# Last group's r, k and v products in 512 columns, two scatter semaphores, GpSimd's last additions and the first x stage reordered

## The diff under test

There are four parts. (1) In the last group r, k and v are computed a channel chunk at a time for both batch rows (512 columns), and VectorE's and ScalarE's work on them goes by chunk too, in the layout that the other groups use. (2) The scatters of units 0 to 7 count on one semaphore and those of units 8 to 15 on another; both are waited for where one was. (3) GpSimd first waits for the norm's scales, then does the first half of its first addition, the low parts of the attention, and the other additions. (4) In the first group the transposes of x come before the second pair of LoRA products on TensorE, VectorE norms three of four tiles instead of two, and the first scan matrix is made after the low parts of x and of the second weight.

```diff
+EARLY_UNITS = range(8)
+EARLY_PIECES = sum(len(UNIT_TILES[u]) for u in EARLY_UNITS)
...
-            sp.wait_ge(made_stored, 16 * PIECES)
+            sp.wait_ge(early_stored, 16 * EARLY_PIECES)
+            sp.wait_ge(late_stored, 16 * (PIECES - EARLY_PIECES))
...
-                                                 made[u][:, i, :], None).then_inc(made_stored, 16)
+                                                 made[u][:, i, :], None)\
+                        .then_inc(early_stored if u in EARLY_UNITS else late_stored, 16)
...
-            pool.wait_ge(made_stored, 16 * PIECES)
+            pool.wait_ge(early_stored, 16 * EARLY_PIECES)
+            pool.wait_ge(late_stored, 16 * (PIECES - EARLY_PIECES))
             for g in range(JOINS):
                 join(g)
-            for half in range(2):
-                add_first(half)
+            pool.wait_ge(gain_ready, GROUPS)
+            add_first(0)
             att_low(LAST)
-            for half in range(2):
-                add_second(half)
+            add_second(0)
+            add_first(1)
+            add_second(1)
...
+                            elif g == 0 and t == 2:
+                                pe.wait_ge(xn_third_ready, 1)
...
-            def project_rkv_half(g, h):
-                cols = half_cols(h)
-                for name, bank in (("r", GU[2 * h]), ("k", GU[2 * h + 1]), ("v", DN[h])):
-                    if name == "v" and h == 0:
+            def project_rkv_late(g, c):
+                for name, bank in (("r", GU[2 * c]), ("k", GU[2 * c + 1]), ("v", DN[c])):
+                    if name == "v" and c == 0:
                         router_end(M0, 1, g)
                     if name == "v":
-                        pe.wait_ge(unit_evicted, WIDE_UNITS.stop - 1 + h)
-                    for c in range(KC):
-                        ins = passes(bank[:, half_cols(c)], [(w_at(w_hi, name, k, slice(c * P, (c + 1) * P)),
-                                                              w_at(w_lo, name, k, slice(c * P, (c + 1) * P)),
-                                                              yT_hi[:, k, cols], yT_lo[:, k, cols])
-                                                             for k in range(KC)])
-                    ins.then_inc(rkv_ps, 1)
+                        pe.wait_ge(unit_evicted, WIDE_UNITS.stop - 1 + c)
+                    passes(bank[:, :], [(w_at(w_hi, name, k, slice(c * P, (c + 1) * P)),
+                                         w_at(w_lo, name, k, slice(c * P, (c + 1) * P)),
+                                         yT_hi[:, k, :], yT_lo[:, k, :]) for k in range(KC)])\
+                        .then_inc(rkv_ps, 1)
...
             lora_pair(0, 2)
-            lora_pair(1, 3)
             pe.wait_ge(const_made, 5)
             transpose_x(0)
+            lora_pair(1, 3)
             first_product(0)
...
-                for t in (2, 3):
+                for t in (2, 3) if g else (3,):
...
-                for t in range(2):
+                for t in range(2 if g else 3):
...
             vector_low(0)
             split_routers()
-            make_scan_matrix((0,))
             x_low(0)
             vector_low(1)
+            make_scan_matrix((0,))
             mid_mul(0, 0, [0])
...
-                    attention_half_start(g, 0)
+                    attention_start(g, 0)
                     gates_end(g)
-                    attention_half_start(g, 1)
+                    attention_start(g, 1)
                     unit_low(10)
                     place_one()
-                    attention_half_scan(g, 0)
+                    attention_scan(g, 0)
                     unit_low(11)
-                    attention_half_end(g, 0)
+                    attention_gate(g, 0)
                     unit_low(12)
-                    attention_half_scan(g, 1)
+                    attention_scan(g, 1)
```

More of the change, by code:

```diff
@@ L196, in build @@
         att = ln[:, :, :].rearrange("p (c b) t -> p c b t", c=KC)
-        att_late = ln[:, :, :].rearrange("p (b c) t -> p c b t", c=KC)
         stats0 = sb("stats0", [P, TILES, 6])
@@ L260, in build @@
         xn_act_ready = sem("xn_act_ready")
+        xn_third_ready = sem("xn_third_ready")
         beta_loaded = sem("beta_loaded")
@@ L358, in build @@
         unit_evicted = sem("unit_evicted")
-        made_stored = sem("made_stored")
+        early_stored = sem("early_stored")
+        late_stored = sem("late_stored")
         joined = [sem(f"joined{g}") for g in range(JOINS)]
@@ L383, in norm_source @@
             return rows[g % 2] if g < 2 else ln
-        def half_cols(h):
-            return slice(h * TIME, (h + 1) * TIME)
         def per_batch(a):
             return a.rearrange("p (b t) -> p b t", b=GB)
-        def att_of(g):
-            return att if g < LAST else att_late
         def att_hi_of(g):
@@ L620, in att_low @@
                     pool.wait_ge(att_hi_ready, at(g, KC, c + 1))
-                    nc.gpsimd.tensor_tensor(per_batch(att_lo_of(g)[:, c, :]), att_of(g)[:, c, :, :],
+                    nc.gpsimd.tensor_tensor(per_batch(att_lo_of(g)[:, c, :]), att[:, c, :, :],
                                             per_batch(att_hi_of(g)[:, c, :]).bitcast(F32), ALU.subtract)\
@@ L1069, in group @@
                     logits(g)
-                    project_rkv_half(g, 0)
+                    project_rkv_late(g, 0)
                     unit_transpose(9)
-                    project_rkv_half(g, 1)
+                    project_rkv_late(g, 1)
                     pe.wait_ge(logit1_read, at(g, 1, 1))
@@ L1166, in x_norm @@
                 act.wait_ge(x_shift_ready, at(g, 1, 1))
-                for t in (2, 3):
+                for t in (2, 3) if g else (3,):
                     nc.scalar.activation(ln[:, t, :], norm_source(g)[:, t, :], ACT.Identity, scale=rstd0[:, t:t + 1],
-                                         bias=shift0[:, t:t + 1]).then_inc(xn_act_ready, 1)
+                                         bias=shift0[:, t:t + 1]).then_inc(xn_act_ready, 1 if g else 2)
             act.wait_ge(small_loaded, 16)
@@ L1227, in att_norm @@
                 for b in range(GB):
-                    nc.scalar.activation(att_of(g)[:, c, b, :], att_of(g)[:, c, b, :], ACT.Identity,
+                    nc.scalar.activation(att[:, c, b, :], att[:, c, b, :], ACT.Identity,
                                          scale=gain_g[:, c, b:b + 1], bias=shift_g[:, c, b:b + 1])\
@@ L1233, in att_high @@
                 act.wait_ge(normed, at(g, 4, GB * (c + 1)))
-                copy(per_batch(att_hi_of(g)[:, c, :]), att_of(g)[:, c, :, :]).then_inc(att_hi_ready, 1)
+                copy(per_batch(att_hi_of(g)[:, c, :]), att[:, c, :, :]).then_inc(att_hi_ready, 1)
             def unit_high(u):
@@ L1406, in x_norm @@
                     .then_inc(x_shift_ready, 1)
-                for t in range(2):
+                for t in range(2 if g else 3):
                     v.tensor_scalar(ln[:, t, :], norm_source(g)[:, t, :], mv0[:, t, 0:1], rstd0[:, t:t + 1],
-                                    ALU.subtract, ALU.mult).then_inc(xn_ready, 1)
+                                    ALU.subtract, ALU.mult).then_inc(xn_ready if t < 2 else xn_third_ready, 1)
             def x_low(g):
@@ L1529, in down_add @@
                         ins.then_inc(down_added, 1)
[L1532 to L1555, removed]
             def y_add(g, h):
@@ L1678, in attention_start, with attention_scan @@
                                 DN[c][:, :].rearrange("p (b t) -> p b t", b=GB), ALU.mult).then_inc(v_used, 1)
-            def attention_end(g, c):
+            def attention_scan(g, c):
                 dve.wait_ge(v_used, at(g, KC, c + 1))
@@ L1685, in attention_end, with attention_gate @@
                 back(ins)
+            def attention_gate(g, c):
                 dve.wait_ge(r_ready, at(g, KC, c + 1))
@@ L1693, in attention_end @@
                 back(ins)
+            def attention_end(g, c):
+                attention_scan(g, c)
+                attention_gate(g, c)
             def moments_start(g):
@@ L1910, in group @@
                     unit_low(9)
-                    attention_half_start(g, 0)
+                    attention_start(g, 0)
                     gates_end(g)
-                    attention_half_start(g, 1)
+                    attention_start(g, 1)
                     unit_low(10)
                     place_one()
-                    attention_half_scan(g, 0)
+                    attention_scan(g, 0)
                     unit_low(11)
-                    attention_half_end(g, 0)
+                    attention_gate(g, 0)
                     unit_low(12)
-                    attention_half_scan(g, 1)
+                    attention_scan(g, 1)
                     pair_add(g, 0)
                     unit_low(13)
-                    attention_half_end(g, 1)
+                    attention_gate(g, 1)
                     pair_add(g, 1)
```

## The computation

```python
xn = layernorm(x)
# layer 0: z = xn @ W.T, h = z + sum_k eta_k * scan(lam_k, z), layernorm(h); and 8 gated experts
x = x + L0_attn(xn) + L0_ffn(xn)       # experts 0 and 1 with low-rank (LoRA) additions to their weights
xn = layernorm(x)
# layer 1, attention
r = sigmoid(xn @ Wr.T); k = xn @ Wk.T; v = xn @ Wv.T
scale = sigmoid(decay) ** pos          # cut
out = r * cumsum(k * v / clip(scale, 1e-10), time) * scale
normed = (out - mean(out, (time, channel))) * rsqrt(var + 1e-5)    # per batch row
normed = normed * gn_weight + gn_bias
# layer 1, experts: the best 2 of 8 for each token
x = x + normed @ Wo.T + sum_top2(gate_e * (xn @ We + b_e))
```

## The kernel as it stood

| | us |
|---|---|
| median of 3 runs | 425.53 |
| lowest, highest | 425.26, 425.53 |
| span of the profiled execution | 425.3 |
| TensorE busy | 413.8 (97%) |
| VectorE busy | 344.0 (81%) |
| ScalarE busy | 182.6 (43%) |
| GpSimd busy | 168.9 (40%) |

### Profiler output for the unedited kernel

The page is one execution under the profiler, slowest core; times in us unless marked ns, Lnnn a source line. Parts: engine busy times, 40 slices in busy tenths (PEclk is TensorE's granted clock), DMA queues, the critical chain, the costliest instruction groups (busy, mean ns, idle before and its releaser), DMA issues.

```text
span 425.3 us, 7364 instructions
## 1 busy us (share of the span) xinstructions
PE 413.8 (97%) x2456; PEld 360.6 (85%) x2456; DVE 344.0 (81%) x1073; ACT 182.6 (43%) x358; POOL 168.9 (40%) x196
## 2 busy tenths in 40 slices
PE   8999999999999999999999999999999999999992
PEld 6688888978889988878889989788889888999872
DVE  6799998898997678989966888899779666668785
ACT  4745454443263536342536143524462253524130
POOL 1556369642136102510154716010720064455662
PEclk9999999999999999999999999999999999999998
DMA  8992699970771220000021300000202933522278
GB/s 275 414 317 97 192 277 279 280 192 0 105 132 64 83 68 0 2 0 2 12 88 42 108 2 0 2 2 0 88 13 72 262 124 117 150 74 88 76 217 289
DMA packets 32453, 48.97 MB, mean 115 GB/s; under 512 B 2728, under 2 KB 26560, under 8 KB 31904
## 3 DMA queue, kind: packets, MB, share of 16 engines
q1 hardware_dynamic: 26128, 36.27, 28.0%
q0 software_dynamic: 5296, 11.42, 10.5%
q10 hardware_dynamic: 992, 0.81, 0.6%
HBM read 24.83 MB, written 23.66 MB: 114 GB/s over the span
## 4 chain that ended last, share of the span: by engine, by line
PE 81%; DVE 9%; DMA 4%; issue 2%; POOL 1%; ACT 1%; DVEq 0%; SPq 0%; POOLq 0%
PE D L740 25%; PE G L740 21%; PE U L740 21%; PE M L740 8%; DMA fetched<-returned 3%; PE D L771 1%; DVE mid_lo L1388 1%; PE M L890 1%; DVE mid L1511 1%; DVE rows L1525 1%; DVE carry_gain L1762 1%; PE M L865 1%; DMA rows<-x 1%; DVE gamma L1764 1%; PE M L763 1%
## 5 line engine op out<-in xcount | busy, mean ns | idle before, releaser
L740 PE MATMUL D<-w_hi,mid_hi 128*128 128x256 f32 x260 | 74.2, 285 | 0.2 <-DVE rows L1525 0.2
L740 PE MATMUL D<-w_hi,mid_lo 128*128 128x256 f32 x260 | 73.5, 283 | 0.0
L740 PE MATMUL D<-w_lo,mid_hi 128*128 128x256 f32 x260 | 73.5, 283 | 0.0
L1131 ACT ACTIVATE mid<-G 128x512 f32<-128x512 f32 x64 | 38.0, 596 | 69.7 <-PE G L740 44.3
L1511 DVE TENSOR_TENSOR mid<-mid,U 128x512 f32<-128x512 f32 x64 | 43.0, 684 | 22.7 <-PE U L740 10.2
L1525 DVE SCALAR_TENSOR_TENSOR rows<-D,weight,rows 128x256 f32<-128x256 f32 x128 | 54.0, 476 | 8.8 <-remote 6.3
L566 POOL TENSOR_TENSOR w_lo<-w_raw,w_hi 128x512 fp32r<-128x512 f32 x35 | 50.3, 1469 | 23.0 <-ACT w_hi L1098 12.2
L1098 ACT ACTIVATE mid_hi<-mid 128x512 fp32r<-128x512 f32 x64 | 39.9, 631 | 38.8 <-DVE mid L1511 37.0
L1388 DVE TENSOR_TENSOR mid_lo<-mid,mid_hi 128x512 fp32r<-128x512 f32 x64 | 49.4, 793 | 4.6 <-ACT mid_hi L1098 3.3
L740 PEld LDWEIGHTS D<-w_hi,mid_hi 128*128 128x128 f32 x260 | 49.7, 191 | 2.1 <-issue 1.3
L740 PE MATMUL G<-xT_hi,w_hi 128*128 128x512 f32 x126 | 50.2, 398 | 0.3 <-POOL w_lo L566 0.3
(11 more groups left out here) (360 smaller groups left out, 939.3 us busy)
## 6 DMA issues: line engine op xcount, KB each, us to landing
sorted_rows<-weighted SPq DMA_DIRECT2D x8, 1542.0 KB, 19.3
stage<-sorted_rows SPq DMA_DIRECT2D x31, 128.5 KB, 2.5
w_raw<-weights SPq DMA_DIRECT2D x2, 1280.0 KB, 14.9
w_raw<-weights SPq DMA_DIRECT2D x2, 1024.0 KB, 23.8
w_raw<-opposite POOLq DMA_DIRECT2D x2, 1024.0 KB
fetched<-returned SPq DMA_DIRECT2D x4, 512.0 KB, 7.2
rows<-x SPq DMA_DIRECT2D x7, 256.0 KB, 3.3
w_raw<-weights SPq DMA_DIRECT2D x2, 768.0 KB, 8.7
```

The source lines that it names most:

```text
L740: ins = nc.tensor.matmul(out_ap, a, b, start=(first and n == 0), stop=(last and n == 3 * len(pairs) - 1))
L1131: nc.scalar.activation(mid[:, c, :], GU[2 * c][:, :], ACT.Silu).then_inc(silu_ready, 1)
```

## On the chip

New time over old: 0.998, so close to no change.

| | before | after |
|---|---|---|
| median of 21 runs, us | 425.53 | 424.71 |
| lowest, highest, us | 425.26, 426.05 | 424.52, 425.59 |
| span of the profiled execution, us | 425.3 | 423.1 |

The ratio of after to before is 0.998, 95% interval 0.9975 to 0.9986: 0.8 us less. The spans of the two profiled executions differ by 2.2 us, and that is not the gain. A run's time is some 1.7 us longer than its span (the profiled execution of after took 424.88 us in all), so a span of 425.3 us does not answer to a time of 425.5 us. Of 77 timed runs of before that stood beside the experiments, 76 have spans of 423.5 to 424.6 us, with a median near 423.7 us, and one of 425.8 us; the profiled one is longer than all but that one.

A forecast was written before the change was run, and what follows sets the result against it. The prediction took VectorE's chain to bound the start, TensorE the last group and DMA the tail. It summed 0.8 + 0.3 = 1.1 us less, 425.5 - 1.1 = 424.4 us, range 423.5 to 425.6 us.

The forecast's parts named there:

- The start gives 0.8 us: First group: with the scan matrix behind x's low part, the gate product and what follows come 0.8 us earlier, all reaching the end.
- 512-column products save 0.3 us: Last group's r, k and v: six 512-column matmuls replace twelve of 256; six blocks save 0.05 us each, 0.3 us.
- TensorE's chain sets when the last unit is scattered: Last group: the ground for counting the 0.3 us saved on TensorE's chain in full.
- Two semaphores: 0 us, GpSimd's order: 0 us: Tail: two semaphores counted 0 us; earlier attention low parts also 0 us, as TensorE is busy and later work awaits the fetch.
- The tail is bound by DMA: End of the kernel: the last fetch, 12.77 us from 407.00 us, sets the time, so GpSimd's new order counts 0 us.
- The way to the other side: Early output stores delay the fetch by 1 us or more and weights' preparation takes up the start's 0.8 us: 426.0 us.

## Review

### Why the gain was 0.8 us, and why most steps of the prediction were sized wrongly

**Total and direction: right.** 424.4 us was forecast, 424.7 us measured, in the range of 423.5 to 425.6 us. The parts of the sum were not those that the runs showed, and the forecast came near in part by luck, because errors cancelled: the start and the 512 columns brought less than was put down for them, and the tail, put at nothing, brought part of what was missing. The gain is 0.19%, just within the 0.2% up to which a result had a chance of 0.30; more than that had 0.64.

In the table, "start" is the reordered first x stage, "512 columns" the last group's r, k and v products with their layout, "semaphores" the two for the scatters and "order" that of GpSimd's last additions; the last two together are the new tail.

| kernel | us | before beside it | difference |
|---|---|---|---|
| start alone | 425.02 | 425.39 | -0.37 |
| 512 columns alone | 425.85 | 425.39 | +0.46 |
| semaphores and order alone | 425.26 | 425.39 | -0.13 |
| start and 512 columns | 425.49 | 425.53 | -0.04 |
| start, semaphores and order | 424.93 | 425.53 | -0.60 |
| start, 512 columns and semaphores | 425.34 | 425.55 | -0.21 |
| start, 512 columns and order | 425.39 | 425.55 | -0.16 |
| whole change | 424.71 | 425.53 | -0.82 |

These are medians. By the 95% intervals three of the differences are clear of noise: the whole change (0.6 to 1.1 us less), start, semaphores and order (0.2 to 1.1 us less) and 512 columns alone (0.1 to 0.9 us more); differences of 0.1 to 0.2 us are at the edge of what the runs resolve.

**Main cause.** The whole change gains 0.8 us because the start brings 0.4 us, which reaches the end with the old tail too, and because two semaphores and GpSimd's new order together turn the cost of the 512 columns into a gain. With start and 512 columns but the old tail the kernel took 425.49 us, as long as before; with the semaphores added 425.34 us, with the order added 425.39 us, with both 424.71 us. Of the 34 runs of those first three kernels none was below 425.06 us, and 19 of the 21 of the whole change were at 424.90 us or below. Either alone is worth 0.1 to 0.2 us, both 0.8 us, since each removes a limit behind which the other stands: with the order alone the last fetch landed at 418.32 us and VectorE's last additions waited for it; with the semaphores alone VectorE itself was late, at 419.35 us. How much is put down to which part depends on the order in which they are added: without the 512 columns the tail was worth 0.2 us on top of the start.

- Two semaphores: with one for all 31 scatters, the scatter of unit 14 started at 398.95 us, after 2.3 us of idle time; with two it started at 398.16 us, after 1.3 us. The first fetch goes out at 403.19 us instead of 403.92 us.
- GpSimd's order: with the two semaphores but the old order, GpSimd's first additions, from 406.63 us, ran on top of VectorE's chain for the norm's scales, whose two-column steps took 1.26 us and 1.22 us instead of 0.16 us. VectorE then carried the chain to the end and began its last additions at 419.35 us. With the new order the scales are done at 407.93 us, GpSimd's addition starts behind them at 408.02 us, and VectorE's last additions begin at 418.25 us. The new order has a price of its own: GpSimd's last addition, from 415.41 us, falls on one of VectorE's, which takes 1.45 us instead of 0.68 us.

By the Trainium skill, SBUF — State Buffer, section "Who interferes with whom", a VectorE instruction with two SBUF inputs contends with a GpSimd instruction that reads SBUF, through a port pair that this section calls an exclusive lock. The traces agree: a 128x2 step waited about one of GpSimd's 1.27 us additions, while VectorE's additions out of PSUM kept their 0.50 us beside GpSimd's work.

How the time is gained behind the last addition is in SyncE's waits from 396 us on (engine, line, what for: us, times, longest us), first of start and 512 columns with the old tail, then of the whole change:

```profile
SPq L96 <- DMA out<-sums_gate: 3.4, 1, 3.4
```

```profile
SPq L98 <- DMA out<-sums_gate: 2.7, 1, 2.7
```

The last additions start only 0.15 us earlier (418.40 to 418.25 us), but the last stores land 0.7 us sooner after their issue; the sum, 0.85 us, is near the 0.78 us between the medians. That the fetches had left the DMA engines earlier and so cleared the way for the stores fits all ten traces: in the six in which the last additions began within 0.1 us of the last fetch's landing, SyncE waited 3.3 to 3.5 us for the last stores, and in the four in which that fetch landed about 1 us or more before them, 2.3 to 2.7 us. From 416 to 418 us the DMA engines' busy share was 0.91 to 1.03 in the six and 0.53 to 0.77 in the four. It was not tried apart.

**"The start gives 0.8 us": half that.** It gave 0.4 us (425.02 against 425.39 us; the gate and up products behind the first one started at 15.04 us instead of 15.44 us). The mechanism was right: VectorE's scan matrix no longer stood in front of x's low part, TensorE's second LoRA pair was the next limit, and nothing later took the gain back. The size was off. The prediction put the gate product at 10.5 to 11.9 us, which leaves a start near 9.5 us for the second LoRA pair. The transposes took 1.43 us instead of 1.09 us, as the third and fourth tile were normed while they ran, and the pair started at 9.85 us; the gate product ran from 10.91 us to 12.57 us. The LoRA factors also landed 0.2 us later in that execution. VectorE's reordering does not pay by itself: moving its scan matrix alone, without TensorE's reordering, made the kernel 1.0 us slower (426.37 us against 425.39 us), since its steps then ran beside GpSimd's low parts of the weights at up to eight times their length. TensorE's reordering alone was not tried.

**"512-column products save 0.3 us": right on TensorE, wrong for the kernel with the old tail.** The six blocks of r, k and v took 8.2 us instead of 8.6 us, and a block of the expert units behind them gave 0.1 us back (1.56 us instead of 1.44 us). With the new tail 0.2 us of this arrived (424.93 to 424.71 us). With the old tail the kernel grew slower: by 0.5 us alone (425.85 us against 425.39 us), and by 0.3 us on top of the start, whose gain of 0.37 us fell to 0.04 us. The step that failed was "TensorE's chain sets when the last unit is scattered", taken to mean that the end follows: the fetch was issued 0.1 us earlier than with the start alone, but it took 13.06 us instead of 12.40 us and landed 0.5 us later. Why the same bytes took longer stays open. The edit does not touch that transfer, and columns, layout and VectorE's order were never changed apart.

**"Two semaphores: 0 us, GpSimd's order: 0 us": wrong.** Without the rest they are nearly that, 0.13 us together; with the rest they decide. "The tail is bound by DMA" was right of the old tail and not of the new one, where the last fetch landed at about 417.3 us and VectorE's last additions, at 418.25 us, waited for VectorE's own work. I counted them by what they add to a chain read from one trace, in which the fetch ended last. The trace had a clue that I passed over: GpSimd began the scatter of unit 14 at 400.68 us, 2.3 us after ScalarE had evicted that unit (398.39 us), where the scatter of unit 12 followed its eviction by 0.75 us. And the order's worth is not that the attention's low parts come early, as the prediction had it. They end at 412.76 us with the new order and at 412.78 us with the old one.

**The way to the other side** (early stores delay the fetch, and weights' preparation swallows the start) did not come about: the first output store went out at 414.04 us in the whole change and at 414.05 us with the old tail, and the start's gain reached the end.

### What to carry to other kernels

When a tail has two near-equal limits, here the last fetch and VectorE's additions, price changes to it together, since each alone shows little. A reordering on two engines should be priced together too, as one half alone can cost more than the whole gains. Before work of VectorE or GpSimd is moved, look at what the other does at the new time: here a GpSimd addition made two small steps of a serial chain on VectorE take 1.26 us and 1.22 us instead of 0.16 us each. And compare a profiled execution's span with the spans of the timed runs before a difference between two traces is believed.

### What the runs showed that was not expected

- GpSimd's scatter of unit 14, the 29th and 30th pieces, starts 3.2 to 3.3 us after the scatter before it in every trace with one semaphore (before, the start alone, 512 columns alone, the scan matrix alone, start and 512 columns, and all but the semaphores) and 2.2 us after it in every one with two, although no wait was added or taken away there. What it waits for could not be told from the traces.
- A VectorE step of 128x2 takes 1.2 to 1.3 us instead of 0.16 us beside a GpSimd operation of 128x512, and one of 128x4 the same.
- The fetch of four times 512 KB took 12.1 and 12.4 us, to the landing of the last, in two kernels with 256-column products and the old scatters (12.8 us in the profiled execution of before), and 12.8 to 13.1 us in three with 512-column ones. With two semaphores it took 12.4 and 11.0 us in two kernels with 256 columns and 12.8 and 13.1 us in two with 512. No cause is shown.
